# Adding weighted expert rows into token sums in DRAM in place of storing and gathering them, in a transformer block with 32 experts

**Profiler page.** The page is one execution under the profiler, slowest core; times in us unless marked ns, Lnnn a source line. Parts: engine busy times, 40 slices in busy tenths (PEclk is TensorE's granted clock), DMA queues, the critical chain, the costliest instruction groups (busy, mean ns, idle before and its releaser), DMA issues.

```text
span 1135.8 us, 21494 instructions
## 1 busy us (share of the span) xinstructions
PE 936.5 (82%) x5221; PEld 715.9 (63%) x5222; DVE 707.2 (62%) x1510; ACT 570.7 (50%) x1445; POOL 384.1 (34%) x433
## 2 busy tenths in 40 slices
PE   5768999899899986786798889999999899897700
PEld 5546667566676664565676667777776677685500
DVE  2468889788788876733355564554555645554754
ACT  2346667657576754322255565555455645552100
POOL 3415233545546351252211121122211211216674
PEclk9969899999999998678899999999999999998955
DMA  7349200000000002144336675665656755736675
GB/s 252 130 169 397 86 1 20 11 10 20 1 20 1 20 2 65 66 75 96 102 114 209 223 229 186 211 216 200 211 172 231 233 188 160 253 102 220 201 211 175
DMA packets 74952, 155.90 MB, mean 137 GB/s; under 512 B 8792, under 2 KB 10840, under 8 KB 74896
## 3 DMA queue, kind: packets, MB, share of 16 engines
q1 hardware_dynamic: 59792, 113.54, 28.9%
q0 software_dynamic: 15104, 41.67, 13.3%
HBM read 107.63 MB, written 47.55 MB: 137 GB/s over the span
## 4 chain that ended last, share of the span: by engine, by line
PE 51%; DVE 15%; issue 11%; POOL 8%; ACT 8%; DMA 5%; POOLq 1%; DVEq 0%; another core or an unknown queue 0%; SPq 0%; ACTq 0%
PE psS L863 23%; PE psS L878 9%; PE psS L668 6%; POOL wbuf L653 5%; ACT probs L1057 4%; DVE probs L1375 3%; POOL rs L503 3%; DVE nmax L1364 2%; DMA xn_scratch<-xn 2%; PE psS L691 2%; PE psF L729 2%; DVE probsT L1397 2%; PE psP L712 1%; PE psF L730 1%; PE psP L813 1%
## 5 line engine op out<-in xcount | busy, mean ns | idle before, releaser
L863 PE MATMUL psS<-wsplit,xT_hi 128*128 (+1 forms) x808 | 263.8, 408 | 22.8 <-DVE wsplit L1454 22.3
L863 PEld LDWEIGHTS psS<-wsplit,xT_hi 128*128 128x128 f32 x808 | 147.0, 190 | 62.4 <-issue 33.8
L863 PE MATMUL psS<-wsplit,xT_lo 128*128 (+1 forms) x404 | 159.1, 394 | 0.0
L622 POOL DMA_INDIRECT xrows<-xn_scratch,idx_cur x85 | 83.6, 984 | 213.5 <-PE psS L668 119.7
L1454 DVE TENSOR_TENSOR wsplit<-wbuf,wsplit (+1 forms) x204 | 131.8, 686 | 37.2 <-ACT wsplit L1095 36.9
L878 PE MATMUL psS<-wsplit,hidT_hi 128*128 (+1 forms) x404 | 138.1, 423 | 15.4 <-DVE hidT_lo L1494 15.4
L1057 ACT ACTIVATE probs<-psS,nmax 128x256 f32<-128x256 f32 x256 | 118.0, 481 | 32.6 <-DVE nmax L1364 32.6
L1095 ACT ACTIVATE wsplit<-wbuf (+1 forms) x204 | 117.6, 631 | 0.0
L1118 ACT ACTIVATE sg<-psS 128x256 f32<-128x256 f32 x101 | 38.8, 384 | 153.7 <-PE psS L863 153.7
L1475 DVE TENSOR_TENSOR hid<-psS,sg 128x256 f32<-128x256 f32 x101 | 42.8, 424 | 105.2 <-ACT sg L1118 103.7
L1459 DVE TENSOR_TENSOR xT_lo<-psS,xT_hi 128x512 fp32r<-128x512 f32 x101 | 69.8, 691 | 49.4 <-ACT xT_hi L1100 49.2
(11 more groups left out here) (176 smaller groups left out, 1745.3 us busy)
## 6 DMA issues: line engine op xcount, KB each, us to landing
wbuf<-in_L_ffn_w SPq DMA_DIRECT2D x32, 1024.0 KB
expert_rows<-orow SPq DMA_DIRECT2D x85, 256.0 KB, 2.5
expert_rows<-xn SPq DMA_DIRECT2D x32, 512.0 KB, 9.9
wbuf<-in_L_ffn_w SPq DMA_DIRECT2D x32, 512.0 KB
x_all<-in_x SPq DMA_DIRECT2D x8, 512.0 KB, 3.5
xn_scratch<-xn SPq DMA_DIRECT2D x16, 256.0 KB, 2.0
out_rows<-x_all SPq DMA_DIRECT2D x16, 256.0 KB, 3.0
wbuf<-in_L_cond_W_emb SPq DMA_DIRECT2D x1, 2048.0 KB, 12.0
```

The source lines that it names most:

```text
L622: pool.indirect_dma_start(out=xrows[:, c, :], out_offset=None, in_=xn_d, in_offset=bass.IndirectOffsetOnAxis(ap=idx_cur[:, c:c + 1], axis= ...
L863: mm = pe.matmul(psG1, xT, w[:, cols], start=start, stop=stop)
```

**Old kernel.**

- time, median of 3: 1136.11 us (1135.52 to 1138.33)
- profiled execution: 1137.75 us, span 1135.8 us
- busy: PE, DVE, ACT, POOL: 936.5, 707.2, 570.7, 384.1 us
- mean granted TensorE clock: 0.93
- DMA: 155.90 MB, mean 137 GB/s

**Reference program.**

```python
C = 2 * N // E                                  # N = T * 4, so C = 512
topk_w, topk_ids = jax.lax.top_k(scores, K)
topk_w = topk_w / jnp.sum(topk_w, axis=-1, keepdims=True)
...
pos = jnp.arange(N) - starts[sorted_eid]
buf = jnp.zeros((E, C, x.shape[1]), x.dtype).at[sorted_eid, pos].set(x[tok], mode='drop')
g, u = jnp.split(jnp.einsum('ech,ehf->ecf', buf, w13), 2, axis=-1)
eo = jnp.einsum('eci,eih->ech', _silu(g) * u, w2)
out_slots = eo[sorted_eid, pos]
routed = jnp.zeros_like(x).at[tok].add(out_slots * flat_w[order][:, None])
shared = _silu(x @ shared_gate_w) * (x @ shared_up_w) @ shared_down_w
out = residual + (routed + shared)
```

**Change tried.** ScalarE scales each tile of expert rows by its slot's weight as it copies it, and GpSimd adds it by an indirect DMA with an add into `sum_rows`, one row for each token, which is set to zero early on. The table of slots holds a token and a weight for each slot (an empty slot points to a spare row and has the weight 0). An add must be complete before another that can touch the same tokens begins: the LAST tile of an expert before the next expert's FIRST, and the FIRST and MID tiles before the next LAST. The last row of each expert is stored on its own, unweighted, for tokens beyond the capacity; TensorE multiplies these rows by a matrix of weights. At the end the sums are loaded back by eight DMAs of 512 KB, and GpSimd adds them into `x_all`.

```diff
-    tab_d = nc.dram_tensor("slot_table", [E * CAP, 1], I32).ap()
-    eo_d = nc.dram_tensor("expert_rows", [E * CAP, D], F32).ap()
+    tab_d = nc.dram_tensor("slot_table", [E * CAP, 2], F32).ap()
+    sum_d = nc.dram_tensor("sum_rows", [NTOK + CAP, D], F32).ap()
+    last_d = nc.dram_tensor("last_rows", [E, D], F32).ap()
...
+        sums_in = in_wbuf(0, (NT, D), "t n")
+        last_in = wflat[:, NT * D:(NT + 1) * D]
...
...
-            eo_cap = eo_d.rearrange("(e c p) d -> e p c d", c=CH, p=P)
...
+            sp.wait_ge(zeros_set, 1)
+            sums_pairs = sum_d.rearrange("(n t p) d -> n p t d", t=2, p=P)
+            for n in range((NTOK + CAP) // (2 * P)):
+                sp.dma_start(sums_pairs[n], xn[:, :, :]).then_inc(sums_zeroed, 16)
...
-            def store(step, row_tile, buf):
-                sp.wait_ge(orow_ready, step + 1)
-                sp.dma_start(eo_t[row_tile], orow[:, buf, :]).then_inc(orow_stored[buf], 16)
...
+            def store_last_row(e):
+
+                sp.wait_ge(last_ready, e + 1)
+                sp.dma_start(last_d[e:e + 1, :] if isinstance(e, int) else last_d[bass.ds(e, 1), :],
+                             last_row[P - 1:P, :]).then_inc(last_stored, 16)
...
+            store_last_row(E - 1)
+            sp.wait_ge(last_stored, 16 * E)
...
+            for j in range(CH):
+                sp.dma_start(last_in[j * E:(j + 1) * E, :], last_d[:, :]).then_inc(last_loaded, 16)
...
+            sum_pairs = sum_d.rearrange("(n t p) d -> n p t d", t=2, p=P)
+            for g in OV_ORDER:
+                for n in (2 * g, 2 * g + 1):
+                    sp.dma_start(sums_in[:, 2 * n:2 * n + 2, :], sum_pairs[n]).then_inc(sums_loaded[n], 16)
+                if g < 2:
+                    for i in range(2 * g, 2 * g + 2):
+                        load_rows(CH + i, before_rear + (2 + i))
...
+            for i, g in enumerate(OV_ORDER):
+                for j in range(CH):
+                    tile = CH * g + j
+                    if tile < NT - CH + 1:
+                        sp.wait_ge(over_added, CH * i + j + 1)
+                        if tile >= SF * CH:
+                            sp.wait_ge(orow_ready, first_rear + (tile - SF * CH + 1))
+                        store_out(tile)
+            for tile in range(NT - CH + 1, NT):
+                sp.wait_ge(over_added, NT)
+                sp.wait_ge(orow_ready, first_rear + (tile - SF * CH + 1))
+                store_out(tile)
...
             def scatter(b):
 
                 pool_wait(scat_ready, b + 1)
+                pool_wait(w_ready, b + 1)
                 for tile in range(TPB * b, TPB * b + TPB):
                     for k in range(TOPK):
                         pool.indirect_dma_start(
                             out=tab_d, out_offset=bass.IndirectOffsetOnAxis(ap=scat_to[:, tile, k:k + 1], axis=0),
-                            in_=tok_id[:, tile:tile + 1], in_offset=None,
+                            in_=entry[:, tile, k, :], in_offset=None,
                             bounds_check=E * CAP - 1, oob_is_err=False).then_inc(scattered, 16)
...
-            def gather(e):
...
+            def gather(c, at):
+                pool.indirect_dma_start(
+                    out=xrows[:, c, :], out_offset=None, in_=xn_d,
+                    in_offset=bass.IndirectOffsetOnAxis(ap=from_cur[:, at:at + 1], axis=0)).then_inc(rows_in[c], 16)
+
+            def add_rows(buf, at):
+                pool.indirect_dma_start(
+                    out=sum_d, out_offset=bass.IndirectOffsetOnAxis(ap=to_cur[:, at:at + 1], axis=0),
+                    in_=orow[:, buf, :], in_offset=None, compute_op=ALU.add).then_inc(orow_stored[buf], 16)
+
+            def expert(e, first, last):
                 before = pool.value_load(meta[0:1, e, 0:1], min_val=SF * CH - 1, max_val=(SF + E) * CH)
-                more_steps = pool.value_load(meta[0:1, e, 1:2], min_val=1, max_val=CH - 1)
-
-                def rows(c):
...
+                more_steps = last_step(e)
+                if not first:
+                    pool_wait(orow_stored[FIRST], 16 * e)
+                for c in range(2):
+                    pool_wait(rows_in[c], 16 * (e + 1))
+                pool_wait(xt_done, before + 1)
+                width = 2 if last else CH
+                pool.tensor_copy(from_cur[:, 0:width], rows_from[:, bass.ds(e * CH + 2, width)]).then_inc(idx_copied, 1)
+                pool.tensor_copy(to_cur[:, 0:CH - 1], rows_to[:, bass.ds(e * CH, CH - 1)]).then_inc(idx_copied, 1)
+                if not first:
+                    pool.tensor_copy(to_cur[:, CH - 1:CH], rows_to[:, bass.ds(e * CH + last_step(e - 1) - CH, 1)]).then_inc(idx_copied, 1)
+                pool_wait(idx_copied, 2 if first else 3 * e + 2)
+
+                def common(tiles):
+                    if not last:
+                        pool_wait(xt_done, before + 2)
+                        gather(0, 2)
+                    if not first:
+                        pool_wait(orow_ready, before + 1)
+                        add_rows(LAST, CH - 1)
+                    if not last:
+                        pool_wait(xt_done, before + 3)
+                        gather(1, 3)
+                    if not first:
+                        pool_wait(orow_stored[LAST], 16 * e)
+                    for c, buf in zip(range(tiles), (FIRST, MID1, MID2)):
+                        pool_wait(orow_ready, before + (c + 2))
+                        add_rows(buf, c)
+                    for c, buf in zip(range(1, tiles), (MID1, MID2)):
+                        pool_wait(orow_stored[buf], 16 * (extra_before(pool, e, c + 1) + 1))
+
                 with pool.If(more_steps > 1):
-                    rows(2)
+                    gather(2, 0)
                     with pool.If(more_steps > 2):
-                        rows(3)
+                        gather(3, 1)
+                        common(3)
                     with pool.Else():
-                        pass
+                        common(2)
                 with pool.Else():
-                    pass
-
-            pool_wait(idx_ready, 1)
-            pool_wait(meta_ready, 1)
-            gather(0)
-            with pool.Fori(1, E) as e:
-                gather(e)
-
-
-            pool_wait(eo_complete, 2)
-            pool_wait(w_split, PIECES * (E + 2))
-
-            def gather_slots(tile, a, combined=None):
...
+                    common(1)
+
+            pool.tensor_copy(to_cur[:, 0:2], rows_from[:, 0:2]).then_inc(from_first, 1)
+            pool_wait(from_first, 1)
+            for c in range(2):
+                pool_wait(xt_done, (SF - 1) * CH + c + 1)
+                pool.indirect_dma_start(
+                    out=xrows[:, c, :], out_offset=None, in_=xn_d,
+                    in_offset=bass.IndirectOffsetOnAxis(ap=to_cur[:, c:c + 1], axis=0)).then_inc(rows_in[c], 16)
+            expert(0, True, False)
+            with pool.Fori(1, E - 1) as e:
+                expert(e, False, False)
+            expert(E - 1, False, True)
+            before = pool.value_load(meta[0:1, E, 0:1], min_val=SF * CH - 1, max_val=(SF + E) * CH)
+            pool_wait(orow_stored[LAST], 16 * (E - 1))
+            pool.tensor_copy(to_cur[:, CH - 1:CH], rows_to[:, bass.ds(last_step(E - 1) + (E - 1) * CH, 1)]).then_inc(idx_copied, 1)
+            pool_wait(idx_copied, 3 * E)
+            pool_wait(orow_stored[FIRST], 16 * E)
+            pool_wait(orow_ready, before + 1)
+            add_rows(LAST, CH - 1)
+
+            for g in OV_ORDER:
+                for tile in range(CH * g, CH * g + CH):
+                    pool_wait(sums_loaded[tile // 2], 16)
+                    if SF * CH <= tile < NT - CH:
+                        pool_wait(orow_ready, before + (tile - SF * CH + 2))
+                    pool.tensor_tensor(x_all[:, tile, :], sums_in[:, tile, :], x_all[:, tile, :], ALU.add).then_inc(sums_added, 1)
...
+            def over_rows(n):
+
+                g = OV_ORDER[n]
+                if n == 0:
+                    pe.wait_ge(overT_sb, 1)
+                    pe.wait_ge(last_loaded, 16 * CH)
+                else:
+                    pe.wait_ge(over_added, CH * n)
+                for j, bank in enumerate(OV_BANKS):
+                    rows = slice(j * E, (j + 1) * E)
+                    mm = pe.matmul(bank, over_wT[rows, g, :], last_in[rows, :], start=True, stop=True)
+                mm.then_inc(over_ps, 1)
...
+                    if i == 0:
+                        pe.wait_ge(over_ready, NB)
+                        pe.wait_ge(idx_ready, 3)
+                        for g in range(CH):
+                            tr = pe.transpose(psP[:, 0, g, :], over_w[:, CH * g:CH * (g + 1), :].rearrange("p t e -> p (t e)"), ident[:, :])
+                        tr.then_inc(overT_ps, 1)
+                    if i >= OV_STEP and i - OV_STEP < CH:
+                        over_rows(i - OV_STEP)
...
```

(161 more changed lines are left out.)

169 lines of the change are left out of this document (89 added, 80 removed).

**Outcome.** The edit cost 11.4% of the run time.

The time after is 1269.13 us (median of 4, 1267.36 to 1272.16) against 1137.22 us before (4 runs): a ratio of 1.114, 95% interval 1.112 to 1.117, so 132 us slower. The forecast was 1090 us in a range of 1062 to 1148.

What follows compares the result with a forecast made beforehand. The prediction took TensorE to set the pace in the expert loop and gathers at the end. From 1136 us it took 66 for the end and added 20 for the loop: 1090 us, range 1062 to 1148.

Steps and rivals of the forecast that it cites:

- The new end: After TensorE's last work: 56 us of gathers and 15 us of hidT_lo waits go, about 5 us return; gain 66 us.
- An add's landing: Expert loop, GpSimd's indirect adds: no row gives the time to landing; taken as 5 to 5.5 us.
- The cost in the expert tiles: Expert loop: GpSimd's chain of 14 to 15 us loses some 0.6 us per expert, 20 us in 32.
- a period of 14.3 us: Expert loop: 14 experts in 200 us give 14.3 us each, the time GpSimd's chain must fit.
- strongest case for slower: Expert loop: an add lands after 6.5 us, the chain takes 17 us, 86 us are lost over 32 experts; 1156 us.
- ScalarE's additions: Expert loop: ScalarE's extra copy of 32 rows, with the weighing put on VectorE, fits beside TensorE; no cost counted.

**Why the prediction was wrong.**

The main cause of the 132 us is that the in-place adds stand in GpSimd's one queue ahead of the row gathers that feed TensorE, and that an add, by its kind of DMA, is longer on its way than a plain write (4.8 us to landing against 2.8). The stretch of the 85 expert tiles grew from 453.8 to 664.3 us, and in it TensorE waits 176.6 us for gathered rows, where before it waited for none. With only the order changed, so that the gathers come ahead of the waits for completed adds, the kernel took 1177 us, not 1269. With only the kind of DMA changed, a plain indirect write in place of the add (which leaves the sums out), it took 1203 us. With both it took 1099 us, and with no adds at all 1100 us. So the order and the kind of DMA together make the whole 170 us that the adds cost, and neither alone does: the order gives 92 us with adds and 104 us with plain writes, and the plain write gives 66 us in the old order and 78 us in the new one. What in the add costs most, its landing, its longer issue (1.6 us against 1.0) or the DMA engines' time, no run separates; the chains below speak for the landing.

Point by point:

- The new end: right. The forecast was that 56 us of gathers behind TensorE's last work and 15 us of its waits go, and that about 5 us come back, a gain of 66 us. From the last expert tile on, the kernel takes 45.3 us where it took 110.1, a gain of 64.8 us. Besides, the first expert tile is done 13.2 us earlier, which was not in the sum. In 488 to 560 us TensorE's waits for rows are 14.2 us before and 4.3 us after; no run isolates why.
- An add's landing: the size was about right. It was put at 5 to 5.5 us without a row and measured 4.8 us (median of 84) in the changed kernel. With the gathers ahead of it, it was 6.5 us.
- The cost in the expert tiles: this step failed. It was put at 20 us and was 210.5 us, of which the adds make 167 us: without them the tiles took 497.1 us. The forecast added up GpSimd's own work in a round (4 us of issues and copies and twice the landing, 14 to 15 us) and held it against a period of 14.3 us, as if that chain ran beside TensorE. But the gather waits for an add, the add for `orow`, `orow` for a down product, and the down product comes after the transposes of rows that a gather brings. The ring closes through TensorE: in a two-tile round 3.7 us for the gather, 4.4 us for transposes, down product and copy, 0.8 us to the issue, 5.1 us for the add, and 2.0 us of copies and register loads, 15.9 us. In the mean a two-tile round took 16.8 us, a three-tile round 25.0 and a four-tile round 28.4. The period was misjudged besides: 14.3 us is a mean over all experts, while 18 of the 32 have two tiles and took 11.7 us before, of which two landings of 5 to 5.5 us alone fill 10 to 11. The strongest case for slower that was named, 1156 us by a slower landing, had the same flaw: the landing was no worse than forecast, and the time was 113 us more.
- The adds' own order (LAST, then FIRST, then the next LAST) is a second limit behind the first, as the timeline reads. With the gathers ahead, two-tile rounds, from one copy of indices to the next, stayed at 17.0 us: two landings of adds (4.8 and 7.4 us in one round) and the issues, copies and register loads between them. Counted from one expert's last copy into `orow` to the next's, they took 11.7 us before the change, 16.9 with the gathers ahead and 13.3 with a plain write in the same order. With adds to separate rows and no order among them, in the old order of the queue and with GpSimd's loop unrolled by two, the kernel took 1165 us. The Trainium skill, "DMA: Bandwidth & Descriptors", section "Rules for kernel authors", says that an accumulate reads its destination and writes it later, with nothing to hold the bytes in between, so the waits for completion can't be dropped where tokens may coincide; no run here dropped them for adds that can touch the same rows.
- The clock was left out of the sum. TensorE's busy time in the expert tiles rose from 425.5 to 486.7 us for the same products, at a mean granted clock of 0.85 in place of 1.00. Just after a wait for rows a pair of matmuls of the down product took 1.20 us, in the next tile 0.71 us. The granted clock of 1.00 is the level of 2.4 GHz; the 0.85 is a mean over stretches at 2.4 and at 1.2 GHz. So about 61 of the 210 us are products at the lower level and 150 us are the waits themselves.
- ScalarE's additions, said to fit beside TensorE: wrong. Without adds, taking out the copy of 32 rows per expert, the weight in the copy to `orow` and a register load (and SyncE's wait for that copy) took the time from 1100 to 1053 us. The copy is 18.9 us busy for 32 experts and the weighed copies 8 us more; copy and register load sit at the start of an expert, ahead of the splitting of the next weights, on which TensorE waits there. In the expert tiles the gain was 48 us: 15 us less of TensorE's idle time and 33 us less of its busy time, at a clock of 1.00 in place of 0.95. How it divides among the three additions is open. In the changed kernel itself TensorE waits only 0.3 us for split weights, so it is not shown that they cost as much there.

With adds and ScalarE's additions gone, the kernel took 1053 us. So the rest of the change is worth 84 us by this run: the end 65 us, the start 15 us, and 5 us in the expert tiles, where this kernel neither stores nor adds any rows. The adds took 169 us and ScalarE's part 47 us of the way from there to 1269.

**What to carry to other kernels.**

When a DMA moves onto a queue that also feeds the bottleneck, draw the whole ring from one feeding transfer to the next, through every engine that works in order, and compare its length with the period, of the smallest rounds first; the queue's own work is only a part. Put the transfers that feed ahead of waits for the ones that drain. Price an idle gap on TensorE by its length and by the slower matmuls behind it, and look whether an engine has slack where the additional work stands, not on average.

**What the hardware showed.**

- An indirect add of a 256 KB tile into DRAM (128 rows of 2 KB) is issued in about 1.6 us on GpSimd and landed after 4.8 us (median); the plain indirect write of the same tile takes 1.0 us and 2.8 us. As an estimate, the queue's share of DMA time less what the gathers alone took (1,090 us of engine time with no adds) leaves 2,556 us of engine time for 84 adds and 942 us for 84 writes: 1.9 and 0.7 us per tile over 16 engines, 2.7 times as much. The packets were 144 and 80 per tile.
- With gathers issued right around the adds, the landing of an add rose from 4.8 to 6.5 us (median), and that of a plain write stayed at 2.7 us. The Trainium skill, "DMA: Bandwidth & Descriptors", section "Issuing engines are not separate DMA queues", says that DMAs started by ScalarE, SyncE or GpSimd run on the same 16 DMA engines and interleave with each other; the longer landing agrees with that, but no run separates it from other causes.
